# Four-stage graph network: groups of 2, 15 x 4 and 2 graphs, with two first stages in the head and two gate stages in the tail

## The chip, the cores and the metric

The kernel runs on one core of a Trainium2 chip. The metric is the device time of one execution in microseconds, as the median of several runs. The engines are named as the profile names them: PE multiplies matrices (PEld is its weight load), DVE and ACT do element-wise work, POOL too, and SP issues the DMAs.

## What is computed

64 graphs, each a matrix of 128 nodes by 256 features, share one adjacency matrix. Four layers follow each other, each wrapped in a residual sum and a layer norm (the reference, cut; the four `_L` functions are told in comments):

```python
x, adj                       # (64, 128, 256), (128, 128)
# L0: einsum('nm,bmd->bnd', adj, x) @ weight + bias
x = _layernorm(x + _L0_gnn_ref(x, adj, L0_gnn_weight, L0_gnn_bias), axis=-1)
# L1: h = x @ W; e = leaky_relu(h@a1 + (h@a2).T) * adj; elu(softmax(e) @ h + beta * h)
x = _layernorm(x + _L1_gnn_ref(x, L1_gnn_W, L1_gnn_a, L1_gnn_beta, adj), axis=-1)
# L2: 8 heads of attention masked by adj, projection o, then o + layernorm(o) * gamma + beta
x = _layernorm(x + _L2_gnn_ref(x, ..., adj), axis=-1)
# L3: three steps (T = 3) of a gated unit:
#   a = adj @ h;  z, r = sigmoid(lin(a) + lin(h));  hv = tanh(lin(a) + lin(r * h))
#   h = (1 - z) * h + z * hv
x = _layernorm(x + _L3_gnn_ref(x, adj, adj, ...), axis=-1)
```

## The kernel before, in words

The graphs go through in 16 groups of four (`G = 4`, `NG = 16`). A group passes three stages, and the names of their steps begin with a letter for each:

- **c**, the first stage, is layers L0 and L1. Its matmuls write the PSUM tile `CP`. The steps on PE are `c_y` (times adjacency), `c_out0`, `c_x1t` (transposes), `c_h`, `c_s2`, `c_et`, `c_hp`. The result is `x2`.
- **m**, the second stage, is the attention L2, in `MP`. It begins on PE with `m_x2t`, eight 128x128 transposes of `x2` (line L926). Then come `m_k`, `m_v`, `m_q`; `m_k`'s result is spread by four DMAs (`m_spread`) into `kd_both`. Then, graph by graph, scores (L1021), maxima on DVE, exponentials on ACT, normalising on POOL, transposes of the probabilities (L1035) and `m_mix` (L1043). Two graphs are in work at a time (`P[b % 2]`). `m_proj`, two layer norms and the transposes `m_x3t` (again L926) end it.
- **g**, the gates, is L3, in `GP` and `GQ`: three steps one after the other, each with `g_a` (L932), 60 matmuls of 128x512 (`g_hu`, `g_r`, `g_z`, `g_v`, `g_u5`), the tanh's on ACT, the update of `ht` on DVE and its transposes `g_turn` (L1107). After the third step `g_res`, statistics, a norm and the store follow.

All values are split in a high and a low part (`_hi` on ACT, `_lo` on DVE), so that each product is three matmuls (`three`, lines L253 to L255).

Each engine runs its instructions in the order of a table of its own (`TENSOR_ORDER`, `SCALAR_ORDER`, `VECTOR_ORDER`, `POOL_ORDER`, `SYNC_ORDER`). An entry such as `m_turn.2+2` means step 2 of `m_turn` of the group that stands two further on than the iteration. `run` plays the same table for each iteration from -4 to 15 and drops entries whose group does not exist; so in a middle iteration the gates of two neighbouring groups, the attention of the next, and the first stages of the two after it are interleaved, while at the start and at the end most entries are absent. The splitting of the weights is hung on entries of the table by `prepare`: those of the attention behind `c_x1hi.1`, those of the gates behind `c_scores` and `c_exp`, each at the first group.

The waits are semaphore counts that each step writes itself. Those that matter at the ends are `m_x2t`'s, which starts when `x2` is normalised and the group before has left `MP`, and `g_a`'s, which starts when `x3` is normalised.

Of the kernel before, what the change touches and what calls it, by code (L numbers as in the profile page):

```python
# [22 lines left out]
G = 4  # L23
NG = B // G
# [16 lines left out]
    g_turn.2+0 m_proj.0+1 m_proj.1+1 g_turn.3+0 g_a.4+0 c_y.1+3 g_a.5+0 g_hu.4+0 g_hu.5+0 g_r.4+0 g_r.5+0  # L41
    g_z.4+0 g_z.5+0 c_out0.0+3 g_v.4+0 g_u5.4+0 g_v.5+0 g_u5.5+0 m_x3t+1 c_out0.1+3 g_a.0+1 m_x2t.0+2
    m_x2t.1+2 g_turn.4+0 g_a.1+1 g_turn.5+0 m_k.0+2 m_k.1+2 g_hu.0+1 m_v.0+2 m_v.1+2 m_q.0+2 m_q.1+2 g_r.0+1
    g_hu.1+1 m_score.0+2 g_r.1+1 g_v.0+1 g_z.0+1 m_score.1+2 g_v.1+1 c_x1t.0+3 m_turn.0+2 c_x1t.1+3 g_u5.0+1
    g_u5.1+1 m_turn.1+2 c_h.0+3 g_z.1+1 c_h.1+3 g_turn.0+1 m_mix.0+2 c_h.2+3 c_h.3+3 m_score.2+2 g_turn.1+1
# [24 lines left out]
    g_rlo.5+1 m_x3sum.1+2 m_stats.3+2 c_x1sum.0+4 m_norm1.0+2 m_norm1.1+2 g_update.4+1 g_update.5+1  # L70
    m_x2lo.0+3 m_x2lo.1+3 m_h0lo+2 g_res+1 m_klo.0+3 m_klo.1+3 g_alo.0+2 g_alo.1+2 g_stats+1
"""
POOL_ORDER = """
    c_rstd.3+2 m_gamma.1+1 m_rstd.2+1 m_rstd.3+1 g_rstd+0 c_rstd.0+3 m_x2b+2 m_keep+1 c_rstd.1+3 m_pnorm.0+2
    m_pnorm.1+2 m_pnorm.2+2 m_pnorm.3+2 c_enorm+3 m_pnorm.4+2 m_pnorm.5+2 m_pnorm.6+2 m_pnorm.7+2 c_rstd.2+3
    c_xb+4 m_residual.0+2 m_rstd.0+2 m_residual.1+2 m_gamma.0+2 m_rstd.1+2
"""
SYNC_ORDER = "c_load+3 m_spread+2 g_store+0"
AHEAD = 4


def gnn_stack(nc, x, adj, adj_t, w0, b0, w1, a_vec, beta, wqkv, wp, bp, gamma, lbeta,
# [5 lines left out]
    with ctx:  # L88
# [138 lines left out]
        def later(g):  # L227

            return not (isinstance(g, int) and g == 0)
# [27 lines left out]
        def run(order, parts, iterate, prepare={}):  # L257

            table = []
            for entry in order.split():
                what, ahead = entry.split("+")
                name, _, k = what.partition(".")
                table.append((parts[name], (int(k),) if k else (), int(ahead), prepare.get(what)))
            most = AHEAD

            def iteration(g):
                for part, k, ahead, ready in table:
                    if not isinstance(g, int) or 0 <= g + ahead < NG:  # L270
                        part(g + ahead, *k)
                    if isinstance(g, int) and g + ahead == 0 and ready:
# [874 lines left out]
```

## Time and profile before

| | |
|---|---|
| median of 3 runs | 1468.52 us (1467.53 to 1469.29) |
| the profiled execution | 1468.72 us, its span 1466.8 us |
| PE busy | 1389.7 us, 95% of the span, 9152 matmuls |
| DVE, ACT, POOL busy | 77%, 67%, 39% |
| mean granted clock of PE | 0.978 of full speed (2.4 GHz) |
| share of PE in the chain that ended last | 92% |
| DMA queue | 38.16 MB, 10.4% of 16 engines' span |

The span is the time from the first to the last instruction; 1.9 us of the execution lie outside it. A busy share is an average over the span. The page also cuts the span in 40 slices of 36.7 us, and PE's row there reads 4, 6, 6 and 7 tenths in the first four, 9 in those after, and 8 and 6 in the last two. A granted clock of 0.5 is the lower of PE's two levels, 1.2 GHz.

### The profile page before, as it was taken

The numbers are of one execution on the slowest core, as the hardware profiler recorded it, in microseconds if no ns is written. First come the engines' busy times: TensorE is split into PE (matmuls) and PEld (weight loads), VectorE is DVE, ScalarE is ACT, GpSimd is POOL, SyncE is SP. The second block draws the span as 40 slices with busy tenths as digits, with TensorE's granted clock in tenths as the row PEclk, the third lists the DMA queues.
The fourth block names the chain that finished last, engine by engine and source line by source line (L and its number), as shares of the span: only waits on it lengthen the run. The fifth ranks groups of instructions, "written<-read, shape, count | busy, mean of one in ns | idle before, by whom it ended". The sixth has DMA issues, their size and how long they took to land.

```text
span 1466.8 us, 27588 instructions
## 1 busy us (share of the span) xinstructions
PE 1389.7 (95%) x9152; PEld 1169.4 (80%) x9152; DVE 1129.1 (77%) x3633; ACT 981.6 (67%) x2620; POOL 574.5 (39%) x843
## 2 busy tenths in 40 slices
PE   4667999999999999999999999999999999999986
PEld 4556888888888888888888888888888888877874
DVE  4555887878788787878878787887878788786654
ACT  3363867767595766758586775858677585866643
POOL 2235243533434353443435244344524433452400
PEclk8779999999999999999999999999999999999998
DMA  5101002020110202010020201002020200101000
GB/s 154 41 4 38 7 1 59 1 59 1 30 30 1 59 2 58 1 30 30 1 59 1 59 1 39 21 2 58 1 59 1 49 11 5 40 1 44 1 15 15
DMA packets 32077, 39.92 MB, mean 27 GB/s; under 512 B 2752, under 2 KB 23744, under 8 KB 31936
## 3 DMA queue, kind: packets, MB, share of 16 engines
q1 hardware_dynamic: 31936, 38.16, 10.4%
q8 instruction: 74, 1.21, 0.3%
q14 instruction: 67, 0.55, 0.1%
HBM read 12.98 MB, written 8.39 MB: 15 GB/s over the span
## 4 chain that ended last, share of the span: by engine, by line
PE 92%; DVE 3%; ACT 2%; issue 1%; POOL 1%; DMA 0%; SPq 0%; ACTq 0%; POOLq 0%; DVEq 0%
PE GQ L253 10%; PE GQ L255 9%; PE GQ L254 9%; PE GP L253 6%; PE GP L255 6%; PE GP L254 6%; PE GP L932 6%; PE MP L253 4%; PE MP L255 4%; PE MP L254 4%; PE MP L1021 4%; PE MP L1035 4%; PE GQ L1107 3%; PE CP L253 2%; PE MP L1043 2%; PE CP L254 2%
## 5 line engine op out<-in xcount | busy, mean ns | idle before, releaser
L428 POOL TENSOR_TENSOR p<-p,prd 128x512 f32<-128x512 f32 x128 | 144.0, 1125 | 286.2 <-DVE prd L796 286.2
L533 ACT ACTIVATE p<-p,pnm 128x128 f32<-128x128 f32 x512 | 199.0, 398 | 13.7 <-DVE pnm L790 13.7
L253 PE MATMUL GQ<-a_lo,w_hi 128*128 128x512 f32 x384 | 159.6, 416 | 0.0
L255 PE MATMUL GQ<-a_hi,w_hi 128*128 128x512 f32 x384 | 152.1, 396 | 0.0
L254 PE MATMUL GQ<-a_hi,w_lo 128*128 128x512 f32 x384 | 151.3, 394 | 0.0
L593 ACT ACTIVATE hv<-GP,bias_v 128x512 f32<-128x512 f32 x96 | 65.9, 686 | 90.7 <-PE GP L255 90.7
L786 DVE CUSTOM_DVE_ANT_0 p<-MP,mask 128x128 f32<-128x128 f32 x512 | 118.4, 287 | 4.8 <-issue 4.7
L863 DVE SCALAR_TENSOR_TENSOR hv<-zt,hv 128x512 f32<-128x512 f32 x96 | 95.3, 993 | 22.9 <-ACT zt L588 19.0
L377 POOL TENSOR_TENSOR gln_ve<-gln_mv,eps 128x4 f32<-128x4 f32 x16 | 3.2, 202 | 275.9 <-DVE gln_mv L697 275.9
L578 ACT ACTIVATE rt<-GQ,bias_r 128x512 f32<-128x512 f32 x96 | 65.5, 682 | 66.9 <-PE GQ L255 66.9
L533 ACT ACTIVATION_READ_ACCUMULATOR p<-p,pnm 128x1 f32 x512 | 100.9, 197 | 0.0
L253 PE MATMUL CP<-w_lo,c_hi 128*128 128x256 f32 (+1 forms) x256 | 80.7, 315 | 14.3 <-DVE c_lo L716 12.6
L588 ACT ACTIVATE zt<-GQ,bias_z 128x512 f32<-128x512 f32 x96 | 65.4, 681 | 40.2 <-PE GQ L255 40.1
L847 DVE SCALAR_TENSOR_TENSOR rt<-rt,ht 128x512 f32<-128x512 f32 x96 | 66.2, 690 | 32.1 <-ACT rt L578 30.7
L253 PEld LDWEIGHTS GQ<-a_lo,w_hi 128*128 128x128 f32 x384 | 72.1, 188 | 23.4 <-issue 6.0
L860 DVE TENSOR_TENSOR hv<-hv,ht 128x512 f32<-128x512 f32 x96 | 66.2, 690 | 28.7 <-ACT hv L593 27.7
L255 PEld LDWEIGHTS GQ<-a_hi,w_hi 128*128 128x128 f32 x384 | 72.2, 188 | 17.5
L542 ACT ACTIVATE pt<-MP 128x512 f32<-128x512 f32 x128 | 74.3, 594 | 14.9 <-PE MP L1035 13.0
L254 PEld LDWEIGHTS GQ<-a_hi,w_lo 128*128 128x128 f32 x384 | 72.3, 188 | 13.7
L253 PE MATMUL GQ<-h_lo,u_hi 128*128 128x512 f32 x192 | 80.4, 419 | 1.8 <-DVE res L880 1.8
L253 PE MATMUL GP<-a_lo,w_hi 128*128 128x512 f32 x192 | 81.6, 425 | 0.0
L837 DVE TENSOR_TENSOR a_lo<-GP,a_hi 128x512 fp32r<-128x512 f32 x96 | 64.1, 684 | 20.8 <-ACT a_hi L573 20.7
(194 smaller groups left out, 4606.9 us busy)
## 6 DMA issues: line engine op xcount, KB each, us to landing
kd_both<-k_both SPq DMA_DIRECT2D x64, 256.0 KB, 4.3
xin<-in_x SPq DMA_DIRECT2D x16, 512.0 KB, 4.7
out<-res SPq DMA_DIRECT2D x16, 512.0 KB, 3.2
p<-in_w SPq DMA_DIRECT2D x2, 256.0 KB, 4.8
p<-in_wqkv SPq DMA_DIRECT2D x2, 256.0 KB, 6.1
pt<-in_w SPq DMA_DIRECT2D x2, 256.0 KB, 3.4
hn<-in_w SPq DMA_DIRECT2D x2, 256.0 KB, 4.2
rt<-in_w SPq DMA_DIRECT2D x2, 256.0 KB, 4.7
```

The costliest lines, as they stand in the source:

```text
L253: pe.matmul(dst, lhs[0], rhs[1], start=start, stop=False, skip_group_check=again)
L254: pe.matmul(dst, lhs[1], rhs[0], start=False, stop=False, skip_group_check=again)
L255: return pe.matmul(dst, lhs[0], rhs[0], start=False, stop=stop, skip_group_check=again)
L428: pool.tensor_tensor(p, p, prd[b % 2][:, block_heads(k_)].unsqueeze(2).to_broadcast((128, HB, N)), ALU.mult).then_inc(sc_norm, 1)
L533: last = act.activation(p[:, h_, :], p[:, h_, :], ACT.Exp, bias=pnm[b % 2][:, h_:h_ + 1], scale=SCALE, accum_out=pden[b % 2][:, h_:h_ + 1])
L542: act.activation(PT[b % 2][:, block_heads(k_), :], heads(MP)[:, block_heads(k_), :], ACT.Copy).then_inc(pt_copied, 1)
L593: act.activation(hv[:, k_, :, :], feat(GP)[:, k_, :, :], ACT.Tanh, bias=bias_v[:, k_:k_ + 1]).then_inc(hv_tanh, 1)
L786: last = dve.tensor_tensor_reduce(p[:, h_, :], heads(MP)[:, h_, :], mask[:, :], 1.0, LOWEST, ALU.add, ALU.max, pmax[b % 2][:, h_:h_ + 1])
L847: dve.scalar_tensor_tensor(out=rt[:, k_, :, :], in0=rt[:, k_, :, :], scalar=1.0, in1=before(n)[:, k_, :, :], op0=ALU.add, op1=ALU.mult).th ...
L860: dve.tensor_tensor(v_, v_, h_, ALU.subtract).then_inc(hv_diff, 1)
L863: dve.scalar_tensor_tensor(out=v_, in0=zt[:, k_, :, :], scalar=1.0, in1=v_, op0=ALU.add, op1=ALU.mult).then_inc(hv_scaled, 1)
L932: last = pe.matmul(feat(ps)[:, k_, b, :], src[:, b, k_ * 128:k_ * 128 + 128], adjt_s[:, :], start=True, stop=True)
```

## The change

The groups become 17, of 2, fifteen times 4, and 2 graphs (`SIZES`); every step handles `SIZES[g]` graphs. Group 1's first stage gets tiles of its own, `c_aside`, made of tiles that the gates do not use yet, with `GP` as its PSUM. The last group's gates get tiles of their own, `g_beside`, made of the first stage's tiles, with `CP` and `MP`. The tables have three parts: a head and a tail in which each entry names its group (`m_x2t.0@0`), and the old table, which now runs for iterations 2 to 11. The weights' splitting is now entries of the head. `x3` of group 0 is transposed into `GQ` instead of `MP`.

```diff
-NG = B // G
+SIZES = (2,) + 15 * (4,) + (2,)
+NG = len(SIZES)
...
+    c_y.0@0 c_y.1@0 c_y.0@1 c_y.1@1 c_out0.0@0 c_out0.0@1 c_out0.1@1 c_x1t.0@0 c_x1t.1@0 c_x1t.0@1 c_x1t.1@1 c_h.0@0
...
+    c_yhi.0@0 c_yhi.1@0 c_yhi.0@1 c_yhi.1@1 layer1_weights c_norm0.0@0 c_x1hi.0@0 c_x1hi.1@0 c_norm0.0@1 c_norm0.1@1
...
-AHEAD = 4
...
+BODY = range(2, 12)
...
+        ASIDE = 1
+        c_own = FirstStage("c", CP, xin, x1, chi, clo, hs, mn)
+        c_aside = FirstStage("ca", GP, as_nodes(ht), as_nodes(hv), ahi, alo, res, x3_kept)
...
+        BESIDE = NG - 1
...
+        g_own = GateStage("g", 0, GP, GQ, x3_kept, res, hn, ht0, ht, hhi, hlo, ahi, alo, rt, zt, rhi, rlo, hv)
+        g_beside = GateStage("gb", BESIDE, CP, MP, half_nodes(xin, 0), half_nodes(xin, 1), half_nodes(x1, 0),
+                             half_feat(x1, 1), half_feat(hs, 0), chi[:, :, 0:2, :], chi[:, :, 2:4, :],
+                             clo[:, :, 0:2, :], clo[:, :, 2:4, :], half_feat(hs, 1), half_feat(mn, 0),
+                             fhi[:, :, 0:2, :], flo[:, :, 0:2, :], half_feat(mn, 1))
+
+        def gate_stage(g):
+            return g_beside if g == BESIDE else g_own
+
+        def first_stage(g):
+            return c_aside if g == ASIDE else c_own
...
+        def turned(g):
+
+            return GQ if g == 0 else MP
...
-            for g in range(-most, 1):
-                iteration(g)
-            for g in range(1, NG):
-                iteration(g)
+            play_all(head)
+            for g in BODY:
+                for entry in body:
+                    what, ahead = entry.split("+")
+                    play(what, g + int(ahead))
+            play_all(tail)
...
-                act.activation(rt[:, k_, :, :], feat(GQ)[:, k_, :, :], ACT.Tanh, bias=bias_r[:, k_:k_ + 1], scale=0.5).then_inc(r_tanh, 1)
+                act.wait_ge(s.r_mm, s.step(g, n) + 1)
+                act.activation(s.rt[:, k_, all_of(g), :], feat(s.gq)[:, k_, all_of(g), :], ACT.Tanh, bias=bias_r[:, k_:k_ + 1], scale=0.5).then_inc(s.r_tanh, 1)
...
             def x2t(g, k_):
-                pe.wait_ge(c_done, 4 * g + 4)
-                if later(g):
-                    pe.wait_ge(ht0_set, g)
-                    pe.wait_ge(h0_hi, g)
-                turn_nodes(MP, x2, k_).then_inc(x2t_mm, 1)
+                pe.wait_ge(c2_done, pairs(g + 1))
+                if g == 1:
+                    pe.wait_ge(o_biased, pairs(g))
+                elif later(g):
+                    pe.wait_ge(g_own.ht0_set, g)
+                    pe.wait_ge(g_own.h0_hi, g)
+                turn_nodes(g, MP, x2, k_).then_inc(x2t_mm, 1)
```

How the tables move instructions, at three places. The first is on PE, where the attention of group 0 begins (the rows that write `MP` from `ident,x` are `m_x2t`). Before:

```order
L254 MATMUL CP<-w_hi,c_lo 128x256
L255 MATMUL CP<-w_hi,c_hi 128x256
L926 MATMUL MP<-ident,x 128x128 x8
L253 MATMUL MP<-f_lo,wk_hi 128x512
L254 MATMUL MP<-f_hi,wk_lo 128x512
```

The last rows of group 1's `c_out0` stand in front of it. Now (`GP`, `ca_s`, `x_kept` and `res` belong to group 1's first stage, L1342 is `c_hp` and L1283 `c_y` of group 2):

```order
L1328 MATMUL GP<-ident,ca_s 128x128 x4
L1335 MATMUL CP<-ident,mn 128x128 x2
L1342 MATMUL CP<-hs,mn 128x256 x2
L1283 MATMUL CP<-adjt_s,xin 128x128 x8
L1335 MATMUL GP<-ident,x_kept 128x128 x4
L1342 MATMUL GP<-res,x_kept 128x256 x2
L1277 MATMUL MP<-ident,x 128x128 x4
L1342 MATMUL GP<-res,x_kept 128x256 x2
L550 MATMUL MP<-f_lo,wk_hi 128x256
```

Group 1 is at the end of its first stage there, instead of near its start.

The second is on ACT, between the exponentials of the first attention scores (`mn`) and the copy of their transposes. Before, the gates' weights (L610) stand there:

```order
L488 ACTIVATE mn,eden<-mn,enm 128x128 x4
L610 ACTIVATE u_hi<-zt 128x512
L610 ACTIVATE w_hi<-hn 128x512
L610 ACTIVATE w_hi<-pt 128x512
L610 ACTIVATE w_hi<-rt 128x512
L610 ACTIVATE u_hi<-zt 128x512
L494 ACTIVATE mn<-CP 128x512
```

Now:

```order
L804 ACTIVATE mn,c_eden<-mn,c_enm 128x128 x2
L811 ACTIVATE mn<-CP 128x256
L816 ACTIVATE mn<-mn 128x512
L804 ACTIVATE x_kept,ca_eden<-x_kept,ca_enm 128x128 x4
L811 ACTIVATE x_kept<-GP 128x512
L780 ACTIVATE c_hi<-CP 128x512
L772 ACTIVATE x<-mn,c_ln_mr,c_ln_rs 128x256 x2
```

The five weight copies went behind the attention's `m_qhi` of group 0, and the exponentials of group 1 came in.

The third is on PE, where the last group's gates begin. Before, with the transposes of its `x3` first:

```order
L926 MATMUL MP<-ident,x 128x128 x8
L932 MATMUL GP<-adjt_s,x 128x128 x4
L1107 MATMUL GQ<-ident,ht 128x128 x4
L932 MATMUL GP<-adjt_s,x 128x128 x4
L1107 MATMUL GQ<-ident,ht 128x128 x4
L253 MATMUL GQ<-h_lo,u_hi 128x512
```

There the group in front makes its very last transposes (`GQ<-ident,ht`). Now (`CP` and `MP` are the last group's, `GP` and `GQ` those of the group in front):

```order
L1277 MATMUL MP<-ident,x 128x128 x4
L1283 MATMUL CP<-adjt_s,x 128x128 x2
L1481 MATMUL GQ<-ident,ht 128x128 x4
L1283 MATMUL CP<-adjt_s,x 128x128 x2
L1283 MATMUL GP<-adjt_s,hn 128x128 x4
L1481 MATMUL GQ<-ident,ht 128x128 x4
L550 MATMUL MP<-c_hi,u_hi 128x256
```

The group in front still has its third step to do (`GP<-adjt_s,hn`), and the last group's three steps of half width stand between its rows.

## Rows read from the trace of the kernel before

**Rows 1.** PE by stretch: us, PE busy (matmuls), granted clock, DMA share, GB/s

```profile
0.00:37.00 37.00, 17.15 (x76) 0.83 0.50 153
37.00:73.00 36.00, 22.36 (x110) 0.78 0.18 39
73.00:110.00 37.00, 25.32 (x188) 0.73 0.02 7
110.00:147.00 37.00, 26.47 (x170) 0.91 0.18 41
1393.00:1430.00 37.00, 33.07 (x167) 1.00 0.05 15
1430.00:1467.00 37.00, 22.51 (x110) 0.88 0.04 15
```

**Rows 2.** Timeline of PE, lines L926 into MP: start, us, operation [idle before]

```profile
57.66 1.45 PE L926 MATMUL MP<-ident,x 128*128 128x128 f32 x8
...
127.39 1.97 PE L926 MATMUL MP<-ident,x 128*128 128x128 f32 x8 [4.04 <-DVE x L825]
...
131.92 1.03 PE L926 MATMUL MP<-ident,x 128*128 128x128 f32 x8
213.77 1.04 PE L926 MATMUL MP<-ident,x 128*128 128x128 f32 x8
216.95 1.04 PE L926 MATMUL MP<-ident,x 128*128 128x128 f32 x8
...
1237.64 1.05 PE L926 MATMUL MP<-ident,x 128*128 128x128 f32 x8
...
1320.03 1.06 PE L926 MATMUL MP<-ident,x 128*128 128x128 f32 x8 [1.23 <-ACT h_hi L566]
1394.35 1.04 PE L926 MATMUL MP<-ident,x 128*128 128x128 f32 x8
```

**Rows 3.** Timeline, ACT and DVE: gates' weights in group 0's first stage, and its norms

```profile
35.49 0.68 DVE L673 TENSOR_TENSOR pt<-pt 128x512 f32<-128x512 f32 x1
...
36.53 0.19 ACT L488 ACTIVATION_READ_ACCUMULATOR mn<-mn,enm 128x1 f32 x1
...
41.09 0.57 ACT L494 ACTIVATE mn<-CP 128x512 f32<-128x512 f32 x1
...
51.06 1.09 ACT L461 ACTIVATE x<-mn,cln_mr,cln_rs 128x256 f32<-128x256 f32 x2 [2.24 <-POOL cln_mr L383]
54.62 1.09 ACT L461 ACTIVATE x<-mn,cln_mr,cln_rs 128x256 f32<-128x256 f32 x2 [2.46 <-POOL cln_mr L383]
```

**Rows 4.** Timeline: scores of graph 0, low part of graph 1's mix, projection

```profile
72.98 0.58 PE L1021 MATMUL MP<-kd_both,f_hi 64*128 64x256 f32 x2 [3.25 <-DMA kd_both<-k_both]
...
93.83 0.42 DVE L801 TENSOR_TENSOR k_both<-MP,k_both 128x256 fp32r<-128x256 f32 x1
...
111.56 0.39 PE L253 MATMUL MP<-wp_lo,k_both 128*128 128x256 f32 x1 [0.96 <-DVE k_both L801]
```

**Rows 5.** Timeline of PE: neighbours of 256 columns early, of 512, of 256 later

```profile
53.18 0.41 PE L253 MATMUL CP<-w_lo,c_hi 128*128 128x256 f32 x1
53.39 0.41 PE L254 MATMUL CP<-w_hi,c_lo 128*128 128x256 f32 x1
...
206.06 0.40 PE L253 MATMUL GQ<-a_lo,w_hi 128*128 128x512 f32 x1
206.29 0.39 PE L254 MATMUL GQ<-a_hi,w_lo 128*128 128x512 f32 x1
...
206.76 0.28 PE L253 MATMUL CP<-w_lo,c_hi 128*128 128x256 f32 x1
206.88 0.28 PE L254 MATMUL CP<-w_hi,c_lo 128*128 128x256 f32 x1
```

**Rows 6.** Groups by line and form: 512 against 256 elements on DVE; weight loads

```profile
L837 DVE TENSOR_TENSOR a_lo<-GP,a_hi 128x512 fp32r<-128x512 f32 x96 | 64.1, 684 | 20.8 <-ACT a_hi L573 20.7
L801 DVE TENSOR_TENSOR k_both<-MP,k_both 128x256 fp32r<-128x256 f32 x64 | 26.7, 418 | 6.7 <-ACT k_both L548 6.2
L253 PEld LDWEIGHTS GQ<-a_lo,w_hi 128*128 128x128 f32 x384 | 72.1, 188 | 23.4 <-issue 6.0
```

**Rows 7.** Timeline of PE: the last group's last turns of steps two and three

```profile
1417.21 0.66 PE L1107 MATMUL GQ<-ident,ht 128*128 128x128 f32 x4 [1.49 <-DVE ht L866]
...
1436.34 0.66 PE L1107 MATMUL GQ<-ident,ht 128*128 128x128 f32 x4 [1.49 <-DVE ht L866]
...
1455.80 0.66 PE L1107 MATMUL GQ<-ident,ht 128*128 128x128 f32 x4 [2.14 <-DVE ht L866]
```

More of the change, by code:

```diff
@@ L40 @@
 TENSOR_ORDER = """
[L41 to L45, printed above, removed]
@@ L227, in later, with first, all_of, pairs @@
         def later(g):
-            return not (isinstance(g, int) and g == 0)
+            return g > 0
+        def first(g):
+            return sum(SIZES[:g])
+        def all_of(g):
+            return slice(0, SIZES[g])
+        def pairs(g):
+            return first(g) // 2
+        def count(g):
+            return SIZES[g] // 2
+        def through(g):
+            return 0 if g == ASIDE else ASIDE if g == ASIDE + 1 else g
+        def c_pair_before(g, i):
+            for e in range(through(g) - 1, -1, -1):
+                if e != ASIDE and i < count(e):
+                    return pairs(e) + i + 1
+            return 0
+        def pair_before(g, i):
+            for e in range(g - 1, -1, -1):
+                if i < count(e):
+                    return pairs(e) + i + 1
+            return 0
+        def norm(g, n):
+            return 2 * pairs(g) + n // 2 * count(g) + n % 2
+        def norm_before(g, n):
+            if n >= 2:
+                return norm(g, n - 2) + 1
+            for e in range(g - 1, -1, -1):
+                if n < count(e):
+                    return norm(e, 2 + n) + 1
+            return 0
+        def turned(g):
+            return GQ if g == 0 else MP
         def two(i):
@@ L573, in a_hi_part @@
-                act.activation(ahi[:, k_, :, :], feat(GP)[:, k_, :, :], ACT.Copy).then_inc(a_hi, 1)
+                act.wait_ge(s.a_mm, s.step(g, n) + 1)
+                if n >= KB or s.later(g):
+                    act.wait_ge(s.z_mm, s.step(g, n - k_))
+                if g == 0 and n == 0:
+                    act.wait_ge(h_mm, first(ASIDE + 1))
+                act.activation(s.ahi[:, k_, all_of(g), :], feat(s.gp)[:, k_, all_of(g), :], ACT.Copy).then_inc(s.a_hi, 1)
             def r_tanh_part(g, n):
+                s = gate_stage(g)
@@ L883, in res_stats @@
+                last.then_inc(s.res_done, 1)
             def res_stats(g):
-                dve.wait_ge(res_done, g + 1)
-                if later(g):
-                    dve.wait_ge(g_rstd, g)
-                stats(range(G), res, g_ln, g_bn, g, g_stats, 4)
+                s = gate_stage(g)
+                dve.wait_ge(s.res_done, g - s.start + 1)
+                if s.later(g):
+                    dve.wait_ge(s.g_rstd, g)
+                stats(range(SIZES[g]), s.res, s.ln, s.g_bn, first(g + 1) - first(s.start), s.g_stats, 4)
@@ L1110, in _ @@
+                pe.wait_ge(s.z_tanh, s.step(g, n) + 1)
+                for b in range(SIZES[g]):
+                    last = pe.transpose(feat(s.gq)[:, k_, b, :], s.ht[:, k_, b, :], ident[:, :])
+                last.then_inc(s.hn_mm, 1)
             run(TENSOR_ORDER, {"c_y": y, "c_out0": out0, "c_x1t": x1t, "c_h": h, "c_s2": s2, "c_et": et, "c_hp": hp,
```

886 lines of the change are left out of this document (590 added, 296 removed).

## The prediction

> **What bounds the kernel now.** I read PE by stretches first [rows 1]. PE is the bound in the middle, where its chain share is 92% by the page, and it has gaps only at the two ends: in the first 147 us it works 91.3, in the last 74 us 55.6. The middle can only be shortened by doing less work, and this change does none less. So I read the ends and the beat between them from one marker, the transposes into MP (L926) [rows 2]. They come twice per group: E, where a group enters the attention, and X, where its attention has ended. The reader sees E at 57.66 (group 0), 131.92 (1), 216.95 (2), 1237.64 (14), 1320.03 (15) and the last X at 1394.35. From E of group 1 to that of group 2 it is 85.0 us, from group 2 to 15 84.9 on the mean: the beat of a PE that is full. In it about 11 us of PE's work belong to a first stage, 23 to an attention, 50 to the gates. The 50 are three steps of 60 matmuls of 512 columns at 0.23 us [rows 5], 14 us, and 3 us of transposes and switches each.
>
> Group 0 alone costs 74.3 us from E to the next E, though its own attention and the first stage beside it are 34 us of work at full pace. That is a chain of engines handing on to each other. A part of it runs at PE's lower clock: the granted clock is 0.73 to 0.91 in the first 147 us [rows 1], and a matmul of 256 columns starts 0.21 us after the one before at 53 us, 0.12 at 206 us [rows 5].
>
> **The change part by part.** I follow the markers into the new kernel; primes are the changed ones, and group 16 is the last half group.
>
> *E0', from 57.66.* Three things leave group 0's first stage. PE no longer does group 1's out0 ahead of the transposes, and the second pair's norm (to 55.7) is not waited for, only the first's (to 52.15) [rows 3]: 57.66 - 52.3 = 5.4 us. The gates' sums and weight copies, which hold DVE from 35.5 and ACT up to 41.1 while the exponentials have ended at 36.8 [rows 3], leave the chain: about 4 us. Half as many elements cost 0.42 where 0.68 stood [rows 6], some ten times in the chain: 2.5 us. Against it, group 1's rows stand between group 0's on every engine, 24 matmuls of its `c_h` at 0.21 us and three waits for it on DVE and ACT, about 1 us net since half of group 0's own `c_h` is gone. E0' = 57.66 - 5.4 - 4 - 2.5 + 1 = 46.8. Its bounds: 42 if group 1's rows are all hidden, 53 if they stand fully in the chain.
>
> *E1', from 131.92.* In the trace the first scores start 15.3 us after E0, waiting for the spread's DMAs; two graphs are done 21.3 us after that (DVE's low part, 93.83 + 0.42), all four just before 111.56 [rows 4]. A half group thus saves 17.3 us. The steps to the scores lose 2 us by half sizes. The gates' weights on DVE lie between maxima and reciprocals, 3 us that the exponentials cover; without that cover they cost their 3. I take 13.5 + 20 + 2.5 for half a projection and its bias = 36 (32 to 42). E1' waits for that bias alone, no more for X: E1' = 46.8 + 36 = 82.8.
>
> *E2', from 216.95.* Between E1' and E2' PE has 23 us of attention, half the gates (27 with its switches) and 12 to 13 of first stages: 63 us, not the 85 of a full beat. So the chain of a whole attention decides: X0 - E0 is 69.7, X15 - E15 is 74.3 with a full group's gates beside it, and X to the next E 3.2 to 4.5 [rows 2]. I take 72.5 + 3.5 = 76; the bounds are 73 and the full beat of 85. E2' = 158.8, where 216.95 stood.
>
> *E15'.* From group 2 to 15 the order is the old one or one like it, 1103.1 us; in the last of these beats (82.4) half a first stage's start comes in: + 1.3. E15' = 1263.2.
>
> *E16' and the tail.* In the trace E15 to X15 takes 74.3, and a next E would follow 3.2 later. The rest of group 16's first stage adds about 2.5 of PE: E16' = 1263.2 + 80 = 1343.2. Its attention of two graphs: 69.7 less 17.3, less 4 for half sizes, plus 2 for sharing ACT and DVE with gates: 50 (46 to 57). Beside it PE does two steps of group 15's gates, 34 us, and 12 of its own. Then a third step of group 15 (17 us) and three half steps (27) stand interleaved: 45 with 1 us of gaps (43 to 52), against steps 19.1 us apart for a group alone [rows 7]. After the last turn (in the trace 1456.46 to 1466.8, 10.3 us) two graphs instead of four leave 8. The span: 1343.2 + 50 + 45 + 8 = 1446.2; with the 1.9 us outside it **1448 us**. The profiled execution (1468.72) is 0.2 above the median, so the same number is the forecast of the median.
>
> As a check by work: the head saves 58 us until E2, but of this 42.5 is the half group that is now done at the end. From E15 the old kernel needs 146.8 us, the new 183, of which 42.5 is the half group: a gain of 6. Together 21 of 1468.
>
> *Two rules of the skill against halves.* DVE's 256 elements take 0.42 us and 512 take 0.68 [rows 6], so two halves cost 22% more than a whole; the sum uses these rows. The Trainium skill (VectorE: DVE Perf Modes, section on the TRN2 errata) says the same of small tiles, that a fixed cost is paid per instruction; the trace agrees. The other one is the third rival.
>
> **The rivals.**
>
> *1. Group 1's attention is as slow as a full beat.* The m chain shares ACT and DVE with group 0's gates, as it did in steady beats. E2' is 9 us later, 1457. For it: X1 - E1 is 81.9 [rows 2]. Against: PE was full then, and X15 - E15 is 74.3 without first stages.
>
> *2. All the gaps close.* E1' at 79, 73 to E2', the tail packed 5 us tighter: 1436. For it: PE still idles 13 us of my E1' to E2'. Against: chains of semaphores leave gaps wherever one group is alone.
>
> *3. Narrow matmuls cost their weight load.* Each new matmul of 256 columns has a new weight, and a load's row lasts 0.19 us [rows 6]. At 0.19 instead of 0.12 the last group's 180 matmuls cost 12.6 us more, and the 24 of its keys and queries 1.7: 1462. For it: each load stands for fewer columns. Against: rows at 0.12 with a new weight each [rows 5]. The Trainium skill (TensorE: Matmul & The Clock Gate, Back-to-back issue gap) says that load and multiply together set the spacing, so that narrow operands lose; the trace at 0.12 and 0.23 does not agree.
>
> *4. PE's clock stays low in the second beat: slower.* Between E1' and E2' PE is not full, and 63 us of work at the lower level would be 126. With a mean granted clock of c the stretch takes 63/c once that exceeds the chain's 76, so from c = 0.83 it costs, at c = 0.65 (97 us) the whole gain is spent, at 0.6 it ends at 1477. For it: 0.73 at 73 to 110 us. Against: 0.91 between 110 and 147, and 1.00 in 1393 to 1430, where PE has gaps as well [rows 1]. The Trainium skill (TensorE: Matmul & The Clock Gate, Part 1) says the lower level is the default and activity lifts it; by that this beat, busier than the head before, would rather stay high.
>
> *5. The change does not start group 1 earlier.* If its first stage, shared out behind group 0's on the same engines, ends near 100 us instead of 55, E1' comes at 102: 1467. Against: the order on PE has group 1 at its last step, `c_hp`, where group 0's attention begins.
>
> **How the numbers follow.** Forecast 1448, chance 0.57, its own range 1440 to 1457; rival 1 0.15, rival 2 0.13, rival 3 0.05, rival 4 0.06, rival 5 0.04. The bounds of the terms are -5/+6 at E0', -4/+6 at E1', -3/+9 at E2', -4/+7 and -2/+7 in the tail; they do not fall together, and as independent errors give -8 and +16: 1437 to 1464 reaches rivals 1 to 3 and leaves out 4, 5 and the forecast's own edges. A measurement can tell about 0.2% (2.9 us) from no change. Faster by more than that: forecast and rivals 1 to 3, 0.90; within it rival 5, 0.04; slower rival 4, 0.06.
>
> **What would show it.** The transposes into MP: four of them near 47, then a whole group's near 83 and 159, the last half group's near 1343, the last turn near 1438. PE's busy share in 0 to 147 us rises from 0.62 to about 0.7. If E1' is right and E2' late with the clock at 1.00, it is rival 1; with a low clock, rival 4. If 256-column matmuls of the last gates start 0.19 apart, rival 3. The prediction is wrong if E1' comes after 95, or if the beat between E2' and E15' is not 84.9.

## The result, and the profile after

The changed kernel takes **1459.47 us** (median of four runs, 1458.42 to 1460.36) against 1468.9 for the kernel before beside it: a ratio of 0.9933, 95% interval 0.9921 to 0.9946. So it gains 9.4 us where 21 were forecast. The time lies in the range (1437 to 1464), but the gain is less than half of the one forecast. The profiled execution has a span of 1456.6 us. From the profile page of the changed kernel, the busy times and two rows of the 40 slices:

```profile
span 1456.6 us, 28022 instructions
PE 1393.0 (96%) x9356; PEld 1175.7 (81%) x9356; DVE 1140.6 (78%) x3692; ACT 990.1 (68%) x2671; POOL 577.4 (40%) x851
PE   6688999999999999999999999999999999999997
...
PEclk8889999999999999999999999999999999999998
```

PE reads 6, 6, 8, 8 in the first four slices, where it read 4, 6, 6, 7. The same by stretch, of the changed kernel (columns: us; PE, PEld, DVE, ACT and POOL busy with their instructions; granted clock; DMA share; GB/s):

```profile
0.00:37.00 37.00, 23.20 (x129) 20.67 (x130) 20.70 (x68) 16.62 (x44) 9.12 (x25) 0.89 0.52 160
37.00:73.00 36.00, 21.75 (x166) 17.81 (x166) 27.15 (x95) 20.76 (x65) 16.77 (x20) 0.88 0.07 15
73.00:110.00 37.00, 31.63 (x213) 27.25 (x212) 22.99 (x107) 21.46 (x70) 12.53 (x23) 0.81 0.19 44
110.00:147.00 37.00, 33.16 (x299) 30.32 (x299) 33.23 (x112) 26.43 (x85) 19.59 (x30) 1.00 0.00 1
...
1393.00:1430.00 37.00, 36.48 (x228) 32.25 (x228) 24.23 (x49) 22.27 (x46) 1.87 (x5) 1.00 0.04 15
```

In the first 147 us PE now works 109.7 where it worked 91.3 [rows 1]. The markers answer to [rows 2]: the timeline of PE in the changed kernel, line L1277 (`x4` is a half group, `x8` a whole one; GQ is X of group 0):

```profile
42.46 0.66 PE L1277 MATMUL MP<-ident,x 128*128 128x128 f32 x4 [0.99 <-ACT x L772]
...
74.88 1.94 PE L1277 MATMUL MP<-ident,x 128*128 128x128 f32 x8 [0.87 <-DVE ob L1155]
...
89.38 0.60 PE L1277 MATMUL GQ<-ident,x 128*128 128x128 f32 x4
...
154.26 1.06 PE L1277 MATMUL MP<-ident,x 128*128 128x128 f32 x8 [1.67 <-ACT h_hi L889]
...
237.19 1.04 PE L1277 MATMUL MP<-ident,x 128*128 128x128 f32 x8
...
336.63 1.04 PE L1277 MATMUL MP<-ident,x 128*128 128x128 f32 x8
...
421.79 1.04 PE L1277 MATMUL MP<-ident,x 128*128 128x128 f32 x8
...
1271.42 1.03 PE L1277 MATMUL MP<-ident,x 128*128 128x128 f32 x8
...
1353.57 0.60 PE L1277 MATMUL MP<-ident,x 128*128 128x128 f32 x4
...
1401.45 0.60 PE L1277 MATMUL MP<-ident,x 128*128 128x128 f32 x4
```

E0 to E4 stand at 42.46, 74.88, 154.26, 237.19 and 336.63, E5 at 421.79. The beats are 32.4, 79.4, 82.9, **99.4** and 85.2 us. Against the forecast, term by term:

| term | forecast | measured | difference |
|---|---|---|---|
| E0' | 46.8 | 42.5 | -4.3 |
| E0' to E1' | 36 | 32.4 | -3.6 |
| E1' to E2' | 76 | 79.4 | +3.4 |
| E2' to E15' | 1104.4 | 1117.2 | **+12.8** |
| E15' to E16' | 80 | 82.2 | +2.2 |
| E16' to X16' | 50 | 47.9 | -2.1 |
| X16' to the end | 53 | 55.2 | +2.2 |
| span | 1446.2 | 1456.6 | +10.4 |

Nearly all of it is in a place that the prediction took for the old middle. From the timeline of the changed kernel, ACT, SP's queue (SPq), DVE and PE around the wait in the beat of 99.4 us:

```profile
203.96 1.12 ACT L772 ACTIVATE res<-res,g_ln_mr,g_ln_rs 128x256 f32<-128x256 f32 x2
...
245.27 3.61 SPq L644 DMA_DIRECT2D kd_both<-k_both  x4
...
248.92 1.17 SPq L649 DMA_DIRECT2D out<-res  x1
...
253.94 1.29 DVE L1231 TENSOR_TENSOR res<-GQ,x_kept 128x512 f32<-128x512 f32 x2 [6.47 <-DMA out<-res]
...
257.00 1.26 DVE L1124 TENSOR_TENSOR f_lo<-MP,f_hi 128x512 fp32r<-128x512 f32 x2
...
258.31 0.58 PE L1386 MATMUL MP<-kd_both,f_hi 64*128 64x256 f32 x2 [4.72 <-DVE f_lo L1124]
```

Group 0's result is ready at 205.1 us. SP issues its store only at 248.92, since `SYNC_ORDER`'s head has `m_spread@2 m_spread@3 g_store@0`, and the spread of group 3 waits for that group's keys. DVE's sum for group 1 rewrites `res`, so it waits 6.47 us for that store. Behind it in DVE's queue stand the low parts of group 3's queries, and PE's scores wait 4.72 us for these. In the window in which that wait ends, and in the one behind it, PE's granted clock has fallen:

```profile
255.00:260.00 5.00, 1.69 (x13) 1.47 (x13) 4.92 (x16) 0.00 (x0) 2.62 (x5) 0.75 0.01 3
260.00:265.00 5.00, 5.00 (x13) 3.93 (x14) 3.98 (x32) 1.65 (x8) 4.19 (x10) 0.57 0.00 0
```

The second window is full, with thirteen matmuls; the next 5 us, at a clock of 1.00, hold 30. By an estimate from these rows (4.7 us of wait and some 3.4 at the lower clock) the two explain some 8 of the 14 us over a full beat; the runs had to show what they are worth, and what the rest is.

### The profile page after: what moved, and what is told of

It is laid out like the page before. It is cut to its first block, busy times and chain, and to the rows that moved or that the text cites. A ratio compares the mean times of both kernels' runs of the same rounds, so it can differ in the third digit from the quotient of the medians.

```text
span 1456.6 us, 28022 instructions
## 1 busy us (share of the span) xinstructions
PE 1393.0 (96%) x9356; PEld 1175.7 (81%) x9356; DVE 1140.6 (78%) x3692; ACT 990.1 (68%) x2671; POOL 577.4 (40%) x851
## 4 chain that ended last, share of the span: by engine, by line
PE 84%; DVE 6%; ACT 4%; issue 2%; DMA 2%; POOL 1%; SPq 1%; ACTq 0%; POOLq 0%; DVEq 0%
PE GQ L550 9%; PE GQ L552 8%; PE GQ L551 8%; PE GP L550 6%; PE GP L551 5%; PE GP L552 5%; PE GP L1283 5%; PE MP L550 4%; PE MP L552 4%; PE MP L551 4%; PE MP L1386 4%; PE MP L1400 3%; PE GQ L1481 3%; PE MP L1408 2%; PE CP L550 2%
## 5 line engine op out<-in xcount | busy, mean ns | idle before, releaser
L550 PE MATMUL GQ<-a_lo,w_hi 128*128 128x512 f32 (+1 forms) x384 | 157.1, 409 | 0.6 <-DVE a_lo L1186 0.6
L552 PE MATMUL GQ<-a_hi,w_hi 128*128 128x512 f32 (+1 forms) x384 | 149.3, 389 | 0.0
L551 PE MATMUL GQ<-a_hi,w_lo 128*128 128x512 f32 (+1 forms) x384 | 149.2, 389 | 0.0
L925 ACT ACTIVATE hv<-GP,bias_v 128x512 f32<-128x512 f32 (+1 forms) x96 | 64.7, 674 | 74.3 <-PE GP L552 74.2
L1212 DVE SCALAR_TENSOR_TENSOR hv<-zt,hv 128x512 f32<-128x512 f32 (+1 forms) x96 | 87.8, 915 | 18.5 <-ACT zt L917 14.9
L905 ACT ACTIVATE rt<-GQ,bias_r 128x512 f32<-128x512 f32 (+1 forms) x96 | 64.0, 670 | 54.3 <-PE GQ L552 54.1
L1209 DVE TENSOR_TENSOR hv<-hv,ht 128x512 f32<-128x512 f32 (+1 forms) x96 | 67.1, 699 | 25.0 <-ACT hv L925 24.5
L551 PEld LDWEIGHTS GQ<-a_hi,w_lo 128*128 128x128 f32 x384 | 72.6, 189 | 12.8
L550 PE MATMUL GQ<-h_lo,u_hi 128*128 128x512 f32 (+1 forms) x192 | 79.8, 416 | 2.6 <-DVE h_lo L1222 2.6
L550 PE MATMUL GP<-a_lo,w_hi 128*128 128x512 f32 (+1 forms) x192 | 79.9, 416 | 1.2 <-DVE a_lo L1186 1.2
L550 PE MATMUL GP<-r_lo,u_hi 128*128 128x512 f32 (+1 forms) x192 | 77.4, 403 | 0.1
```

What stands on the lines that cost most here:

```text
L550: pe.matmul(dst, lhs[0], rhs[1], start=start, stop=False, skip_group_check=again)
L551: pe.matmul(dst, lhs[1], rhs[0], start=False, stop=False, skip_group_check=again)
L552: return pe.matmul(dst, lhs[0], rhs[0], start=False, stop=stop, skip_group_check=again)
L905: act.activation(s.rt[:, k_, all_of(g), :], feat(s.gq)[:, k_, all_of(g), :], ACT.Tanh, bias=bias_r[:, k_:k_ + 1], scale=0.5).then_inc(s.r_ ...
L925: act.activation(s.hv[:, k_, all_of(g), :], feat(s.gp)[:, k_, all_of(g), :], ACT.Tanh, bias=bias_v[:, k_:k_ + 1]).then_inc(s.hv_tanh, 1)
L1209: dve.tensor_tensor(v_, v_, h_, ALU.subtract).then_inc(s.hv_diff, 1)
```

## Experiments

**The store moved, alone.**

```diff
-    ... c_load@4 m_spread@2 m_spread@3 g_store@0 g_store@1
+    ... c_load@4 m_spread@2 g_store@0 m_spread@3 g_store@1
```

> The changed kernel with one entry moved: SyncE's store of group 0 stands ahead of the spread of group 3 instead of behind it. The beat from the transposes of group 3 (E3) to those of group 4 (E4) was 99.4 us in the changed kernel, where a full beat is 85.1. Theory A: the store is what costs it, since VectorE's sum into res for group 1 waits for that store and group 3's attention is queued behind it. Then E3 to E4 is about 85 us (83 to 88) and the time falls by 11 to 14 us, to 1445 to 1449. Theory A2: only what the wait shows directly belongs to the store, 4.7 us of TensorE's wait and some 3.4 us at the lower clock behind it, and the rest is the hand-written order of that beat: E3 to E4 about 91, time about 1451. Rival B: the hand-written order is the cause and another wait takes the place of this one: E3 to E4 stays at 97 to 100, time 1458 to 1460.

Measured: 1452.87 us (0.9887 of the kernel before, 0.987 to 0.9903), 6.6 below the changed kernel. From its timeline, SPq, DVE, and the markers E2, E3, E4:

```profile
156.87 1.07 PE L1277 MATMUL MP<-ident,x 128*128 128x128 f32 x8 [0.67 <-ACT h_hi L889]
...
207.64 0.39 SPq L649 DMA_DIRECT2D out<-res  x1
...
239.72 1.04 PE L1277 MATMUL MP<-ident,x 128*128 128x128 f32 x8
...
251.05 1.29 DVE L1231 TENSOR_TENSOR res<-GQ,x_kept 128x512 f32<-128x512 f32 x2 [1.06 <-PE GQ L1481]
...
331.69 1.04 PE L1277 MATMUL MP<-ident,x 128*128 128x128 f32 x8
```

The store goes out at 207.64, DVE no longer waits for it, and E3 to E4 is 92.0 us: theory A2, not A. Half of the excess of that beat is the store. In the other half no wait stands out, as PE's windows from E2 to E3, E4 and E5 show in the same run (us, PE busy with its matmuls, granted clock, DMA share, GB/s):

```profile
156.87:239.72 82.85, 79.97 (x529) 1.00 0.07 17
239.72:331.69 91.97, 91.20 (x606) 1.00 0.10 24
331.69:416.88 85.19, 85.12 (x574) 1.00 0.10 26
```

The beat of 92 us has 606 matmuls where the next has 574, and the beat in front only 529: the markers are shifted against the work, and the two beats are to be taken together. E2 to E4 is 174.8 us where two full beats are 170.2: 4.6 us more. PE idles 3.7 us of the 174.8 in short waits, the longest 1.15 us.

**The late store left, its tile doubled.** `res_of(g)` gives group 0 a result tile of its own, and the sum for group 1 waits for no store:

```diff
+        res_0 = sb("res_0", [128, SIZES[0], D])
...
-                if s.later(g):
+                if s.later(g) and g > 1:
                     dve.wait_ge(stored, 16 * g)
```

> The changed kernel with the store left where it is, late, but group 0's result in a tile of its own, so that the sum into res for group 1 has nothing to wait for. This takes the wait away and leaves the late store. Theory A (it is the reuse of res): as with the moved store, E3 to E4 about 85 us, time 1445 to 1449. If the late transfers themselves cost (the store and the spread on the DMA queues, or group 4's load behind them), E3 to E4 stays near 99 and the time near 1459. Rival B: stays near 1459 too.

Measured: 1452.26 us (0.987 to 0.9899), E3 to E4 92.3: not the 85 of theory A, but the same as with the store moved. The store still goes out late, at 250.51, and costs nothing: the price was the reuse of `res`, not the transfers.

**The same fault in another place.** On the kernel with the store moved:

```diff
-    ... m_spread@14 g_store@12 m_spread@15 g_store@13 ...
+    ... m_spread@14 m_spread@15 g_store@12 g_store@13 ...
```

> The kernel with the store moved ahead (first run of this call), and the same mistake made in another place on purpose: the store of group 12 stands behind the spread of group 15. VectorE's sum for group 13 then waits for it, with group 15's low parts of the queries queued behind. Theory A: the beat from the transposes of group 15 to those of group 16 grows by 8 to 15 us from about 82, and the time is 8 to 15 us above that of the first run of this call, about where the changed kernel is. Rival B: no place for a store costs more than 2 us; the time is within 2 us of the first run.

Measured: 1459.68 us, 6.8 above the kernel with the store moved, below the expected 8 to 15 but the same price as in the head. DVE's sum waits 6.23 us there:

```profile
1283.68 1.29 DVE L1231 TENSOR_TENSOR res<-GQ,x_kept 128x512 f32<-128x512 f32 x2 [6.23 <-DMA out<-res]
```

**What each half of the change is worth.** The next runs take the parts apart, on the kernel with the store moved: the sizes with the old order on every engine, and each hand-written end alone with the old order at the other. PE's head and the start of its tail, by hand (-) and old (+):

```diff
-    c_y.0@0 c_y.1@0 c_y.0@1 c_y.1@1 c_out0.0@0 c_out0.0@1 c_out0.1@1 c_x1t.0@0 ...
+    c_y.0@0 c_y.1@0 c_out0.0@0 c_x1t.0@0 c_x1t.1@0 ... c_hp.0@0 c_y.0@1 c_y.1@1 c_out0.0@1 ...
...
-    c_y.1@15 g_turn.2@12 m_proj.0@13 g_a.4@12 g_turn.3@12 ... g_turn.5@15 g_r.4@16 g_hu.5@16 ...
+    g_turn.2@12 m_proj.0@13 m_proj.1@13 g_turn.3@12 g_a.4@12 ... g_a.4@16 g_a.5@16 g_hu.4@16 g_hu.5@16 ...
```

> Half groups at both ends alone: the sizes of the change, but on every engine the order of the kernel before, its one repeating row of work played for 17 groups (so no first stages side by side, and the last gates behind those in front; the store in its old place). Theory: the half groups bring nothing by themselves, since each is one more chain of engines handing on. Head: the second first stage runs beside group 0's attention and group 1 enters after X0, so E1 near 108 us where the changed kernel has 75; the end is as in the run with the gates one after the other, 77 us after the last attention. With the run with the store moved at 1453, that is 1453 + 22 + about 25 = 1500 (1485 to 1510): slower than before. Rival: the half groups are the change and the two overlaps are a trimming: 1455 to 1465.

> The new head (two first stages side by side, store moved ahead), and from group 12's gates on the order of the kernel before. Against the run with the store moved this takes away all of the hand-written end, where the run with the gates one after the other took away only the overlap of the last gates. If the overlap is what the end is worth, the time is the same as that run's 1475 (1472 to 1478); if the rest of the hand-written end matters too, above 1480.

> The order of the kernel before up to group 1's gates and store, on the half-group sizes, and the new end. If the two ends add up, this is 1453 plus what the head costs in the run with the old order throughout less 22: about 1478 (1465 to 1490), with E1 near 108 us and E1 to E2 near 80. Rival: a late group 1 is caught up before group 2 enters, since TensorE has gaps between E1 and E2: E2 within 10 us of 157 and the time below 1463.

| | old end | new end |
|---|---|---|
| whole groups, old order | 1468.9 | |
| half groups, old head | 1480.70 (1.0061 to 1.0095) | 1470.44 (1.0001 to 1.0019) |
| half groups, new head | 1462.49 (0.9941 to 0.9973) | 1452.87 (0.987 to 0.9903) |

(In brackets the interval of the ratio to the kernel before.) The half groups alone cost 11.8 us; 31 were expected, and 1480.70 lies below the expected 1485 to 1510. The new head is worth 17.6 to 18.2 and the new end 9.6 to 10.3, whichever stands at the other side: they add up. The old end on the new head, at 1462.49, came out better than either expectation (1472 to 1478, or above 1480); the new end on the old head, at 1470.44, lies inside its 1465 to 1490. With the old head E1 stands at 109.03 as expected, but E2 at 182.05, since E1 to E2 takes 73.0 us and not 80; with the old end E16 to the last attention's end takes 66.5 us instead of 47.9, and the rest 46.7 instead of 54.7.

**The overlap at the end undone by hand.** Every entry of the last group's gates goes behind the last of the group in front, on each engine (31 entries on PE, 38 on ACT, 23 on DVE):

```diff
-    ... m_x3t@16 g_a.0@16 g_turn.2@15 g_a.1@16 g_a.4@15 g_turn.3@15 g_hu.0@16 ...
+    ... m_x3t@16 g_turn.2@15 g_a.4@15 g_turn.3@15 ... g_turn.5@15 g_a.0@16 g_a.1@16 ...
```

> The kernel with the store moved ahead (first run of this call), and on every engine the gates of the last half group put behind all gates of the group in front: the tiles stay apart, only the order beside each other is undone. If the part of the change at the end is worth what its working said, group 15's third step stands alone after the last attention (19 us instead of 17) and then three half steps run alone, each a chain with few of its 10 us of TensorE work beside it; by steps 19.1 us apart for a whole group and fewer elements I expect 14 to 16 us each: the end comes 19 + 45 + 8 = 72 us after the last attention instead of 55, so the time is 12 to 20 us above the first run of this call. Rival: TensorE is the bound there anyway and the half steps run at their work, 10 to 11 us each: less than 4 us above.

Measured: 1474.93 us, 22.1 above, slightly past the expected 12 to 20. After the last attention the end takes 77.3 us. Its last stretch:

```profile
1417.00:1471.60 54.60, 34.73 (x220) 32.03 (x220) 21.79 (x60) 17.96 (x44) 3.80 (x9) 0.79 0.04 15
```

A chain alone leaves PE busy 64% of the time, and the clock is 0.79. The old order at the end does better (1462.49): there the last attention takes 66.5 us, with more of the gates in front beside it, and 46.7 remain. Pulling the gates apart without giving the attention its old partners is the worst of the three.

**Entering the attention after X0.** The `if g == 1` of `x2t` goes, and `m_x3t@0` and the copies of its result stand ahead of group 1's on each engine.

```diff
-    ... m_proj.0@0 m_x2t.0@1 m_x2t.1@1 m_k.0@1 m_k.1@1 m_v.0@1 m_v.1@1 m_q.0@1 m_q.1@1 m_x3t@0 ...
+    ... m_proj.0@0 m_x3t@0 m_x2t.0@1 m_x2t.1@1 m_k.0@1 m_k.1@1 m_v.0@1 m_v.1@1 m_q.0@1 m_q.1@1 ...
```

> The kernel with the store moved ahead, and group 1 enters the attention as every other group does: its transposes stand behind those of group 0's result, on all engines, and wait for these to be copied. The prediction put group 1's entry at the projection's bias, not at X0. E1 moves from 76 to X0 + 3 to 4 us, about 93. Theory: the chain of a whole attention decides from there, so E2 follows by the same 17 us less the little that group 0's gates then stand less in its way: time 12 to 17 us above 1453. Rival: E1 to E2 is bound by the gates of group 0 beside it, which do not move: E2 moves by less than 6 us and the time by less than 6.

Measured: 1464.04 us, 11.2 above the kernel with the store moved, between theory and rival. E1 moves to 86.67 only, since X0 itself comes earlier (84.33, it stood behind group 1's keys and queries); E2 follows by 7.7 us. So the early entry is worth 8 to 11 of the head's 18 us.

**The old order from the second beat on.** In the head the part that belongs to the turns 0 and 1 of the repeating row is replaced by that row:

```diff
-    ... g_u5.3@0 m_mix.3@1 m_proj.0@1 g_turn.2@0 g_turn.3@0 m_proj.1@1 g_a.4@0 c_y.0@3 c_y.1@3 g_a.5@0 ...
+    ... g_u5.3@0 m_mix.3@1 c_y.0@3 g_turn.2@0 m_proj.0@1 m_proj.1@1 g_turn.3@0 g_a.4@0 c_y.1@3 g_a.5@0 ...
```

> The kernel with the store moved ahead, and on every engine the hand-written order of the head ends earlier: the two turns of the repeating row that lie between the end of group 1's attention and that of group 3's follow the order of the kernel before, word for word. In the run with the store moved, E2 to E4 takes 174.8 us (82.9 and 92.0) where two full beats are 170.2, though no store is late. Theory: the hand-written order of these two beats is the remaining cost, so E2 to E4 becomes 170 to 171 and the time falls by 3 to 5 us, to 1448 to 1450. Rival: it is the filling of the pipeline after a head that left TensorE no work in stock, which any order has to pay: E2 to E4 stays at 174 to 175 and the time at 1452 to 1454.

Measured: 1457.88 us, 5.0 worse. From its timeline, E1 to E4:

```profile
76.34 1.94 PE L1184 MATMUL MP<-ident,x 128*128 128x128 f32 x8 [0.87 <-DVE ob L1062]
...
161.02 1.06 PE L1184 MATMUL MP<-ident,x 128*128 128x128 f32 x8 [0.28 <-ACT h_hi L796]
...
251.64 1.04 PE L1184 MATMUL MP<-ident,x 128*128 128x128 f32 x8
...
336.69 1.04 PE L1184 MATMUL MP<-ident,x 128*128 128x128 f32 x8
```

E2 to E4 is 175.7, no shorter than with the order by hand, and E1 to E2 is 84.7, longer. So the theory is out, and the time is above the rival's too. The two orders do not pay in the same place: here PE idles 4.0 us between E2 and E4, and 3.74 of them are one wait, for the low part of group 1's state in the gates:

```profile
170.46 0.50 PE L457 MATMUL GQ<-h_lo,u_hi 128*128 128x512 f32 x1 [3.74 <-DVE h_lo L1087]
```

Behind the old head the old order takes 170.1 us for the two beats after E2, with PE idle for 0.2. So for the old order it is the new head in front that makes the difference. Whether another order of these two beats could avoid the 4.6 us, no run shows.

**PE's waits filled.** E1 to E2 takes 79 to 81 us with the new head and 73 with the old one, and the granted clock behind E1 differs: from 76 to 100 us it is 0.66 to 0.86 in the one, in the first 24 us behind E1 it is 1.00 in the other. So 13 matmuls of no use go ahead of eight waits, six of group 0's attention and the first two of group 1's:

```diff
+            def fill(g, n):
+                for _ in range(n):
+                    pe.matmul(GQ[:, 0, 0:512], W0[0][:, 0, 0:128], W0[0][:, :, :].rearrange("p k d -> p (k d)"), start=True, stop=True)
...
-    ... m_turn.1@0 m_mix.0@0 m_turn.2@0 m_turn.3@0 m_mix.1@0 m_proj.0@0 ...
+    ... m_turn.1@0 fill.2@0 m_mix.0@0 fill.1@0 m_turn.2@0 m_turn.3@0 m_mix.1@0 fill.1@0 m_proj.0@0 ...
```

> The kernel with the store moved ahead, and 13 matmuls of 512 columns with no use, written into GQ while it is free, stand on TensorE ahead of eight waits of group 0's attention (one to three at each, less time than the wait there took). This adds work and takes nothing away. In the run with the store moved, the granted clock is 0.76 from 76 to 100 us; in the run of half groups in the old order it is 1.00 in the first 24 us after E1, and there E1 to E2 is 73.0 us instead of 80.7. Theory: the clock makes the difference. With the waits filled, the clock after E1 is above 0.9 and E1 to E2 falls to 74 to 77; E1 itself moves by under 1.5 us; time 2 to 5 us below 1453. Rival: the clock stays where it is, or E1 to E2 is set by ScalarE and VectorE: E1 to E2 79 to 81 and time 1452 to 1455.

Measured: **1447.6 us** (0.984 to 0.9867), 5.3 below the kernel with the store moved and the fastest of all. The windows of the kernel with the store moved:

```profile
60.00:76.00 16.00, 9.61 (x80) 7.78 (x76) 7.05 (x32) 9.48 (x34) 6.69 (x6) 0.71 0.00 0
76.00:88.00 12.00, 10.45 (x46) 8.78 (x47) 6.86 (x19) 4.18 (x8) 3.91 (x8) 0.66 0.05 12
```

and with the waits filled, with its markers E1 and E2:

```profile
60.00:76.00 16.00, 10.35 (x96) 7.71 (x97) 9.10 (x43) 11.23 (x42) 8.49 (x8) 1.00 0.00 0
...
76.00:88.00 12.00, 10.88 (x66) 8.97 (x64) 7.69 (x24) 5.56 (x11) 6.20 (x14) 1.00 0.34 73
...
75.39 1.06 PE L1277 MATMUL MP<-ident,x 128*128 128x128 f32 x8 [0.64 <-DVE ob L1155]
...
151.75 1.06 PE L1277 MATMUL MP<-ident,x 128*128 128x128 f32 x8 [1.67 <-ACT h_hi L889]
```

PE's busy time hardly changes (9.61 to 10.35 of 16 us, with more matmuls in it), but the clock goes from 0.71 and 0.66 to 1.00 and 1.00; from 88 to 100 us it is 0.86 in both. E1 to E2 goes from 80.7 to 76.4. The whole beat, with the store moved and then with the waits filled too:

```profile
76.13:156.87 80.74, 70.97 (x552) 63.63 (x553) 61.38 (x227) 53.10 (x164) 36.31 (x58) 0.91 0.11 27
...
75.39:151.75 76.36, 66.65 (x555) 59.88 (x555) 61.17 (x227) 52.99 (x164) 36.48 (x58) 0.98 0.11 26
```

All eight profiles with the new head and no fill (the changed kernel's among them) show 0.66 to 0.71 from 60 to 76 us and 0.50 to 0.69 from 76 to 88.

**Both together.** The old order from the second beat on, and the fill.

> The two former runs of this call together: old order from the second beat, and the filling matmuls. If they act on different stretches, their differences to 1453 add up: 1444 to 1447 if both theories hold.

Measured: 1452.44 us. The expected 1444 to 1447 needed both theories, and the one on the order had failed. The fill again saves 5.4 us, now on the worse order: it is independent of that order.

**The fill in the kernel before.**

```diff
             def score(g, b):
+                if g == 0 and b < 3:
+                    fill((4, 4, 1)[b])
```

The other fills stand in the same way ahead of the first `k`, `proj` and `x3t`, two `out0`, one `et` and one `turn`.

> The kernel before, unchanged but for 32 of the same useless matmuls of 512 columns on TensorE, ahead of its long waits between 46 and 127 us (5 and 6 ahead of the two out0, 4 ahead of each of the first two scores, 5 ahead of the turns of the first result, one or two at five others). It asks whether the filling pays in the old head too, or only after a half group. There the granted clock is 0.75 to 0.88 from 43 to 125 us. Theory: the clock rises to above 0.9, E0 to E1 falls from 74.3 by 4 to 8 us, and the time by as much, to 1461 to 1465. Rival: the old head's chain runs over ScalarE, VectorE and the spread's transfers, TensorE's pace matters little, and the time stays within 2 us of 1469.

Measured: 1468.96 us, ratio 0.9995 (0.9986 to 1.0005), no change, and E0 to E1 is 74.0 us where it was 74.3. The clock rose in part. The windows of the kernel before:

```profile
60.00:76.00 16.00, 10.60 (x60) 8.57 (x60) 6.10 (x23) 4.64 (x9) 3.54 (x5) 0.88 0.44 98
76.00:88.00 12.00, 9.51 (x72) 7.71 (x74) 5.75 (x41) 9.61 (x40) 4.00 (x7) 0.73 0.01 2
88.00:100.00 12.00, 6.58 (x59) 4.81 (x58) 8.24 (x57) 9.62 (x44) 4.35 (x5) 0.83 0.01 2
```

and with the fill:

```profile
60.00:76.00 16.00, 11.72 (x70) 9.16 (x68) 7.08 (x35) 6.11 (x16) 4.37 (x8) 1.00 0.43 98
76.00:88.00 12.00, 9.71 (x81) 7.96 (x81) 5.32 (x36) 9.57 (x39) 3.46 (x5) 0.86 0.01 2
88.00:100.00 12.00, 8.32 (x56) 6.08 (x57) 8.33 (x51) 8.51 (x37) 4.08 (x4) 0.79 0.01 2
```

From 60 to 88 us the clock went from 0.88 and 0.73 to 1.00 and 0.86, from 88 to 100 it fell from 0.83 to 0.79. So the theory's condition, above 0.9, was met in one window of three, and the higher clock of two windows gave no time back; as far as it goes, that speaks for the rival, by which PE's pace matters little in the old head. What a fill that holds the clock up throughout would bring there stays open.

## Why the prediction missed

**The step that failed** is E15', "from group 2 to 15 the order is the old one or one like it, 1103.1 us". 1117.2 us were measured, 12.8 more than the term with its 1.3. The head's own rows reach to group 3's attention, and one entry of SP's is not like the old ones: the old row has each store ahead of the next spread, the new head has group 0's behind group 3's. I followed PE, DVE, ACT and POOL at the two ends and did not price SP's queue, though the store's tile is the one that the next group's sum rewrites. The runs give the store 6.6 to 7.2 us (moved or untied in the head, repeated in the tail: 6.6, 7.2, 6.8). Another 4.6 us are the two beats behind E2 (by the markers E2 to E4 took 182.4 us, and 174.8 with the store moved, against 170.2); that these are as full as those of before was assumed, not derived. Why they are longer stays open: the new head is in front of them in every run that pays, but that it leaves PE less work in stock is an argument that no run tests. The prediction named its own sign for this: "the beat between E2' and E15' is not 84.9".

**E1' to E2' 76: the size was missed by 3.4**, and the clock behind E1 accounts for it. The fourth rival had a low clock cost nothing until its mean over this beat falls below 0.83, as the chain would hide it. The mean was 0.92 in the changed kernel, and with the store moved 0.91; by that formula nothing was to be lost. Yet with the waits filled, at a mean of 0.98, the beat falls from 80.7 to 76.4. So the low clock at the start of the beat comes on top of the chain, as a few us that neither the sum nor the rival's formula had. The sentence drawn from the Trainium skill (TensorE: Matmul & The Clock Gate, Part 1), that this beat "would rather stay high", was drawn too early: the clock was 0.69 from 76 to 88 us. What the same part of the Trainium skill says, that activity lifts the clock, agrees with the filled run, where 1.00 stands for 0.71 and 0.66.

**E0' and the beat to E1'** came 4.3 and 3.6 us shorter than forecast, inside their bounds and near the lower ends, 42 and 32. For E0' that end stood for group 1's rows hidden between group 0's; no run separates this from the other terms there. The fifth rival is out, E1' is at 74.9. These 7.9 us are also what kept the time inside the range: with the head as forecast, the other differences would have given about 1466.6.

**The tail** was right in each term to 2.2 us, and in sum to 2.3. The third rival is out. In the timeline of the changed kernel the last group's matmuls of 256 columns, each with a new weight, start 0.12 us apart:

```profile
1438.22 0.28 PE L551 MATMUL MP<-c_hi,u_lo 128*128 128x256 f32 x1
1438.34 0.28 PE L552 MATMUL MP<-c_hi,u_hi 128*128 128x256 f32 x1
```

**The first rival** had E2' 9 us later; E1' to E2' at 79.4 is nearer to the forecast than to 85, and at 76.4 with the waits filled it is at the forecast. **The second** was right on E1' (74.9, before its 79) and wrong on the beats that follow and on a tighter tail. **The work check** had a gain of 6 at the end; from E15 the new kernel needs 185.2 us, not 183, so it is 4. In the head it had 58 - 42.5 = 15.5; 20.2 were measured. The two make 24.3, and the beats between E2 and E15 take back 14.1: the 10.2 by which the span is shorter. The range has a slip that changes nothing: -8 from 1448 is 1440, not 1437, and the second rival's 1436 lies just outside either.

Taken together: with the store moved and the waits filled, the kernel takes 1447.6 us, where 1448 was forecast for a kernel in which neither costs anything. That the two numbers are this close is luck, errors that cancel: in that run E1 comes 7.4 us before its forecast, while E2 to E15 takes 5.3 us more than its own, the tail 1.7 and E1 to E2 0.4.

## What to carry to other kernels

When an order is rewritten by hand, every queue is to be walked, that of the DMA issuer too: a store behind a wait of a later stage holds its tile, and the engine that rewrites the tile holds all that is queued behind it. The two beats behind the changed head took 4.6 us more than steady ones, so the first beats after such a head need a term of their own. Where PE waits often in a serial head, read the granted clock of the beat behind as well, since that beat can pay for those waits: here 4.3 us of it came back when they were filled, while in the kernel before a partly raised clock gave nothing back.

## What was not expected of the hardware

A few us of useless matmuls in the waits can be a net gain: 13 of them, 512 columns each, took 5.3 us off, as the granted clock went from 0.71 to 1.00 between 60 and 76 us and from 0.66 to 1.00 between 76 and 88. In the kernel before, 32 of them took nothing off. A single wait of 4.72 us in the middle of a full stretch was followed by a window at 0.57. The price of a late store was the same in the head and in the tail, 6.6 and 6.8 us, with waits of 6.47 and 6.23 us on DVE.
